# Spreading route rows pair by pair in slots, loading half the weights from ScalarE's queue and normalising ahead of the experts on ScalarE

## The chip, the cores and the metric

The kernel runs on one core of a Trainium2 chip. The metric is the device time in microseconds (us), the median of the runs shown.

## The reference, cut to what matters

```
x  = L0_attn_x                       # [4, 512, 128] f32
x1 = x + LN(attn(LN(x)))             # 16 heads of 8, band |q-k| <= 16, biases bq bk bv bo
x2 = LN(x1)
s  = softmax(x2 @ cls_w.T)           # 40 experts: 32 routed, 8 that return their input
w  = 2.5 * s on the top 6 of (s + bias), else 0
y  = x2 * sum(w[32:40]) + sum_e w[e] * (silu(x2 @ gate_e.T) * (x2 @ up_e.T)) @ down_e.T
out = x1 + LN(y)                     # LN without gain, eps 1e-5
```

All 512 tokens of a sequence go through all 32 routed experts; the weight w is zero where an expert was not picked.

## The kernel before

There are four sequences (NSEQ), and the work is a pipeline written out by hand. `run_steps` calls `step(a, b, late, early)` six times for each engine: sequence `a` is in attention, `b` goes from the heads to the routing, `early` is in the first half of its experts and `late` in the second half. I call these steps 0 to 5. Step 0 has only `a`; step 1 has `a`, `b` and the first eight pairs of `early`; steps 2 and 3 have all; step 4 has no `a`; step 5 has only `late`. A step has 16 slots, -8 to 7, of three phases each. In every slot one pair of experts is worked on: slots -8 to -1 take pairs 8 to 15 of `late`, slots 0 to 7 pairs 0 to 7 of `early`. Tables `PE_AT`, `ACT_AT`, `DVE_AT` and `POOL_AT` say in which slot and phase an engine does each other piece of work. An engine works strictly in the order of its own program, so a wait holds all that stands behind it.

A pair in slot s goes like this. TensorE (PE) makes gate and up (`gate_and_up`, six matmuls, L1001 to L1003), ScalarE (ACT) takes silu (L566), VectorE (DVE) multiplies by up (`gate_up`, L778), and one slot later GpSimd (POOL) multiplies by the route weights of the pair (`weigh`, L442), whose result PE contracts with the down weights at slot s+5 (`expert_down`, L1022). The gate has one PSUM bank, so the gate of a slot waits for the silu of the slot before. `gated` has 6 buffers (GB), `hidden` 4 (HB).

The route weights reach POOL through DRAM. `route_t` [32, 512] is stored to `route_dram` (`store_route`, L297) and read back with each row broadcast to 64 partitions into `route_wide`, a ring of 12 pairs. These reads (L307) are cut in chunks of 1, 1, 2, 4, 4, 4 pairs, two DMAs each: the first four chunks right after the store (`spread_route_first`), the last two after `spread_values` (`spread_route_last`).

All DMAs of the steady state are issued by SyncE (SP), in the order of a sequence: `load_x`, `load_x_again` (L321, waits for the heads to be turned), `part_queries_keys` (L279, 12 DMAs, waits for the low parts of queries and keys from POOL), the route store and first reads, `spread_values` (L288, 16 DMAs from `v_rows` to `v_own`), the last route reads, `store`, `keep`. `v_own` is what `mix_values` needs (L957, PE, first half at slot 7, second half at slot -8 of the next step). In step 0 the weights come in halves (`load_weights`, L345 and L347, 1.5 MB each): half 0 at the start, half 1 between `part_queries_keys(0)` and `spread_values(0)`.

The norm ahead of the experts: DVE adds the attention (`add_attention`), takes mean and variance of `x1` and signals; POOL raises the variance to -0.5 (`second_deviations`, L416); DVE makes `x2` with four tensor_scalars (`second_norm`, L665, called x in the rows), one per tile of 128 tokens. PE turns `x2` (`turn_x2`, L892 into score_ps), ACT copies it (`take_x2`, L546), and logits, softmax, top 6 and the route follow.

## Time and profile before

| | |
|---|---|
| median of 3 runs | 302.99 us (301.8 to 303.53) |
| the profiled execution | 301.13 us |
| its span, first to last instruction | 299.4 us |
| PE / DVE / ACT / POOL busy | 78% / 65% / 43% / 40% of the span |
| mean granted clock of TensorE | 0.922 |
| DMA | 31.10 MB, 104 GB/s on average |

The profile is of one execution. A busy time is the time in which the engine ran an instruction; what stands in square brackets behind a row is how long the engine had been idle before it and what released it. "issue" means that the profile shows nothing that the engine waited for. SP rows show only how long SP took to issue DMAs, not their landing.

### The profile page before, as it was taken

How to read it: one execution, taken by the hardware profiler on the slowest of the kernel's cores; microseconds unless marked ns; L12 is line 12 of the kernel's file. 1: busy time of each engine (PE TensorE's matmuls, PEld its weight loads, DVE VectorE, ACT ScalarE, POOL GpSimd, SP SyncE). 2: the span in 40 equal slices, each digit the busy share in tenths (PEclk: the TensorE clock that was granted, in tenths of full speed). 3: DMA queues.
4: the chain of work that ended last, by engine and by line, in shares of the span. 5: the costliest groups of instructions: out<-in, count | busy, mean ns of one | idle time of the engine just before them, and what ended most of it. 6: DMA issues, size and time to landing. Idle time of an engine off the chain costs nothing. (4 is left out here: it accounts for less than half of the span.)

```text
span 299.4 us, 5523 instructions
## 1 busy us (share of the span) xinstructions
PE 233.2 (78%) x2079; PEld 155.2 (52%) x2079; DVE 193.4 (65%) x497; ACT 128.3 (43%) x198; POOL 120.9 (40%) x126
## 2 busy tenths in 40 slices
PE   0673537648897599999976999999779789999960
PEld 0262436326564366666554766655457446656620
DVE  4168794558988237799696487996964783352330
ACT  1451241544386024751873357428733362342202
POOL 4020000340265137734336385353354734588513
PEclk9998578875998979999999899999999999999995
DMA  7926911113484930136768302285861004993001
GB/s 156 180 55 144 141 30 39 35 37 75 122 194 96 228 96 28 40 82 174 144 163 199 109 1 56 76 212 101 204 188 37 0 0 120 226 218 115 1 0 35
DMA packets 39789, 31.10 MB, mean 104 GB/s; under 512 B 16682, under 2 KB 30802, under 8 KB 39762
## 3 DMA queue, kind: packets, MB, share of 16 engines
q1 hardware_dynamic: 39186, 30.42, 43.9%
q0 software_dynamic: 144, 0.26, 0.6%
q8 instruction: 16, 0.26, 0.4%
q10 hardware_dynamic: 432, 0.07, 0.1%
q14 instruction: 11, 0.09, 0.1%
HBM read 22.98 MB, written 1.31 MB: 81 GB/s over the span
## 5 line engine op out<-in xcount | busy, mean ns | idle before, releaser
L442 POOL TENSOR_TENSOR pair_sb<-pair_sb,route_wide 128x512 f32<-128x512 f32 x64 | 81.8, 1284 | 83.9 <-DMA route_wide<-route_dram 37.4
L566 ACT ACTIVATE pair_sb<-gate_ps 128x512 f32<-128x512 f32 x64 | 38.3, 598 | 89.3 <-PE gate_ps L1003 88.8
L1022 PE MATMUL y_ps<-pair_sb,down_t 128*128 128x512 f32 x128 | 68.1, 619 | 0.0
L1001 PE MATMUL gate_ps<-x_hi,gu_hi 128*128 128x512 f32 x64 | 43.8, 685 | 7.3 <-ACT pair_sb L566 7.3
L778 DVE TENSOR_TENSOR pair_sb<-pair_sb,up_even 128x512 f32<-128x512 f32 x32 | 21.9, 684 | 24.5 <-ACT pair_sb L566 16.3
L778 DVE TENSOR_TENSOR pair_sb<-pair_sb,up_odd 128x512 f32<-128x512 f32 x32 | 21.8, 681 | 18.7 <-PE up_odd L1003 7.3
L1001 PEld LDWEIGHTS gate_ps<-x_hi,gu_hi 128*128 128x128 f32 x64 | 12.5, 196 | 26.1 <-ACT pair_sb L566 13.3
L1022 PEld LDWEIGHTS y_ps<-pair_sb,down_t 128*128 128x128 f32 x128 | 22.8, 195 | 5.9 <-issue 2.6
L1003 PE MATMUL gate_ps<-x_lo,gu_hi 128*128 128x512 f32 x64 | 25.5, 398 | 0.0
L400 POOL TENSOR_TENSOR x_rstd<-x_var,minus_half 128x4 f32<-128x4 f32 x4 | 4.1, 1017 | 52.8 <-DVE x_neg L660 52.8
L1002 PE MATMUL gate_ps<-x_hi,gu_lo 128*128 128x512 f32 x64 | 25.4, 397 | 0.0
L689 DVE TENSOR_REDUCE row_max<-score_ps 128x8 f32<-128x512 f32 x32 | 20.7, 683 | 2.2 <-PE score_ps L938 2.2
L538 ACT ACTIVATE probs<-probs 128x1024 f32<-128x1024 f32 x16 | 16.3, 1052 | 13.3 <-DVE probs L694 13.2
L934 PE MATMUL score_ps<-band_bf,ident_bf 128*128 128x512 bf16 x32 | 13.7, 428 | 10.0 <-DVE probs L694 7.1
L694 DVE TENSOR_TENSOR probs<-score_ps,row_max 128x512 f32<-128x512 f32 x32 | 20.6, 686 | 0.6
L700 DVE STREAM_TRANSPOSE probs_t<-probs 128x1024 f32<-128x1024 f32 x16 | 18.8, 1217 | 0.0
L1002 PEld LDWEIGHTS gate_ps<-x_hi,gu_lo 128*128 128x128 f32 x64 | 12.6, 196 | 9.3 <-issue 9.2
L679 DVE TENSOR_SCALAR q_own<-qk_parts,own_head 96x1024 f16<-96x1024 f16 x32 | 15.4, 541 | 0.2 <-DMA qk_parts<-qk_split 0.2
L938 PEld LDWEIGHTS score_ps<-qk_parts,q_own 96*128 96x128 f16 x256 | 12.9, 104 | 4.7 <-issue 1.7
L957 PE MATMUL work_b<-v_own,probs_t 128*32 128x36 f32 x512 | 7.4, 220 | 9.9 <-issue 9.9
L938 PE MATMUL score_ps<-qk_parts,q_own 96*128 96x64 f16 x256 | 14.1, 202 | 0.0
L1003 PEld LDWEIGHTS gate_ps<-x_lo,gu_hi 128*128 128x128 f32 x64 | 12.2, 191 | 2.9
(162 smaller groups left out, 423.6 us busy)
## 6 DMA issues: line engine op xcount, KB each, us to landing
route_wide<-route_dram SPq DMA_DIRECT2D x24, 512.0 KB, 8.3
qk_parts<-qk_split SPq DMA_DIRECT2D x48, 68.0 KB, 2.0
...
route_wide<-route_dram SPq DMA_DIRECT2D x16, 128.0 KB, 3.0
...
```

What stands on the lines that cost most here:

```text
L442: pool.tensor_tensor(hidden[:, p % HB, :], gated[:, n % GB, :], route_wide[:, n % RING, :], ALU.mult).then_inc(hidden_ready, 1)
L538: act.activation(probs[:, u, :], probs[:, u, :], ACT.Exp, scale=scale).then_inc(probs_ready, 1)
L566: act.activation(silu_sb[:, p % 2, :], gate_ps[:], ACT.Silu).then_inc(silu_ready, 1)
L689: last = dve.tensor_reduce(row_max[:, i], found(i), AX_X, ALU.max)
L694: dve.tensor_tensor(below, found(i), row_max[:, i].unsqueeze(2).broadcast_to([P, HALF, KW]), ALU.subtract).then_inc(shifted_ready, 1)
L700: dve.transpose(probs_t[:, hf, 2 * gp:2 * gp + 2, :], probs[:, u, :].rearrange("p (g c) -> p g c", g=2)).then_inc(probs_t_ready[hf], 1)
L778: dve.tensor_tensor(gated[:, n % GB, :], silu_sb[:, p % 2, :], up_ps[p % 2][:], ALU.mult).then_inc(gated_ready, 1)
L938: last = pe.matmul(score_ps[:, i, KW * b:KW * (b + 1)], q_own[:, 2 * gp + i, hf * HALF + b].rearrange("p h q -> p (h q)"), qk_parts[:, 1, ...
L1001: pe.matmul(ps, w_hi, a_hi, start=start, stop=False)
L1002: pe.matmul(ps, w_lo, a_hi, start=False, stop=False)
L1003: return pe.matmul(ps, w_hi, a_lo, start=False, stop=stop)
L1022: pe.matmul(y_ps[:], down_t[:, p, :], hidden[:, p % HB, :], start=(p == 0), stop=(p == PAIRS - 1)).then_inc(down_done, 1)
```

## The change

It has three parts.

1. `SP` gets the same slot structure as the other engines. The route reads become two DMAs per pair (`spread_route(e, p)`), each pair issued two slots ahead of the slot of its gate (AHEAD = 2), but pairs 0 to 2 together right after the store (AT_ONCE = 3). `spread_values` is cut in four pieces of four DMAs, at slots 0 to 3. The ring shrinks from 12 pairs to 8, and each slot of the ring has its own semaphore. `load_x` for the next sequence moves to slot 4; `x_again`, `parts`, `keep` and `store` have slots -7, -3, 7 and 7.
2. Half 1 of the weights is issued from ACT's queue, in slot 0 of step 0, and each half has its own semaphores.
3. `second_norm` moves from DVE (slot -5, phase 2) to ACT (slot -4, phase 0), as out = a_rstd * x1 + x1_shift. DVE adds one `negative_mean`, POOL one multiplication (x1_shift).

```diff
@@ -60,10 +60,9 @@
     NSTAGE = len(STAGES)
     GB, HB = 6, 4
     LAG = 5
-    RING = 12
-    CHUNK_ENDS = (1, 2, 4, 8, 12, 16)
-    CHUNKS = tuple(zip((0, *CHUNK_ENDS), CHUNK_ENDS))
-    CHUNKS_FIRST = 4
+    RING = 8
+    AHEAD = 2
+    AT_ONCE = 3
...
         route_out = sem("route_out")
-        route_in = [sem(f"route_in_{c}") for c in range(len(CHUNKS))]
+        route_in = [sem(f"route_in_{r}") for r in range(RING)]
...
@@ -232,14 +232,15 @@
         TURNED_SECOND = {-8: range(8, 12)}
 
 
+        SP_AT = dict(x_again=-7, parts=-3, values=(0, 1, 2, 3), x=4, keep=7, store=7)
         PE_AT = dict(mix_second=(-8, 2), turn_heads=(-7, 2), project=(-6, 0), turn_xn=(-6, 2), queries_keys=(-5, 1),
                      turn_x2=(-3, 0), logits=(-3, 1), values=(-1, 0), turn_route=(-1, 2),
                      scores=((1, 1), (2, 2), (3, 2), (4, 2)), turn_y=(6, 0), mix_first=(7, 1))
-        ACT_AT = dict(take_heads=(-7, 1), first_norm=(-7, 2), take_xn=(-6, 2), queries=(-5, 2), keys=(-4, 1),
+        ACT_AT = dict(take_heads=(-7, 1), first_norm=(-7, 2), take_xn=(-6, 2), queries=(-5, 2), second_norm=(-4, 0), keys=(-4, 1),
                       take_x2=(-3, 0), route_exp=(-2, 0), values=(-1, 0), take_route=(-1, 2), take_y=(4, 0),
                       exps=((3, 1), (4, 0), (6, 0), (6, 0)), tail_norm=(7, 2))
         DVE_AT = dict(divide=(-8, 2), first_statistics=(-8, 2), attention_statistics=(-6, 0), add_attention=(-5, 0),
-                      second_norm=(-5, 2), route_shift=(-3, 1), route_scores=(-2, 0), find_top=(-2, 0),
+                      route_shift=(-3, 1), route_scores=(-2, 0), find_top=(-2, 0),
                       weigh_experts=(-1, 0), queries_01=(-1, 1), queries_23=(0, 1),
                       shifts=((1, 1), (2, 2), (3, 2), (5, 0)), queries_23_first=(1, 2), tail_statistics=(6, 0),
                       probs=((5, 2), (6, 2), (6, 0), (7, 0)))
...
@@ -261,6 +262,17 @@
                 step(a, a - 1, a - 2, a - 1)
             step(None, NSEQ - 1, NSEQ - 2, NSEQ - 1)
             step(None, None, NSEQ - 1, None)
+
+        gu = w_gu[0:ROUTED].rearrange("(p e) (s i) h -> e i p s h", e=2, s=2)
+        down = w_down.rearrange("e h i -> h e i")
+        def load_weights(eng, half):
+            pairs = slice(HP * half, HP * (half + 1))
+            for e in range(2):
+                for s in range(2):
+                    eng.dma_start(gu_rows[half][INNER * e:INNER * (e + 1), :, s, :],
+                                 gu[e, :, pairs, s, :]).then_inc(gu_in[half], 16)
+            eng.dma_start(down_rows[half].rearrange("h p (e i) -> h (p e) i", e=2),
+                         down[:, 2 * HP * half:2 * HP * (half + 1), :]).then_inc(down_in[half], 16)
 
...
-            def spread_values(a):
+            def spread_values(a, c):
 
                 sp.wait_ge(v_rows_ready, 2 * (a + 1))
-                for c in range(4):
-                    rows, n = slice(QB * c, QB * (c + 1)), len(range(c, NC, 4))
-                    for h in range(HPG):
-                        sp.dma_start(v_own[QB * h:QB * (h + 1), c:NC:4, h, :],
-                                     v_rows[rows, 0:n, HG * h:HG * (h + 1), :].rearrange("k n g d -> k n (g d)")
-                                     ).then_inc(v_own_in, 16)
+                rows, n = slice(QB * c, QB * (c + 1)), len(range(c, NC, 4))
+                for h in range(HPG):
+                    sp.dma_start(v_own[QB * h:QB * (h + 1), c:NC:4, h, :],
+                                 v_rows[rows, 0:n, HG * h:HG * (h + 1), :].rearrange("k n g d -> k n (g d)")
+                                 ).then_inc(v_own_in, 16)
 
             def store_route(b):
 
                 sp.wait_ge(route_t_ready, b + 1)
-                for c in range(len(CHUNKS)):
-                    at_least(sp, route_in[c], 32 * b)
+                for r in range(RING):
+                    at_least(sp, route_in[r], 32 * (PAIRS // RING) * b)
                 sp.dma_start(route_dram, route_t[:]).then_inc(route_out, 16)
                 sp.wait_ge(route_out, 16 * (b + 1))
 
-            def spread_route(b, c):
-
+            def spread_route(e, p):
+
+                n = e * PAIRS + p
                 rows = route_dram.rearrange("(p e) t -> e p t", e=2)
-                begin, end = CHUNKS[c]
-                at = (PAIRS * b + begin) % RING
-                at_least(sp, hidden_ready, PAIRS * b + end - RING)
-                for e in range(2):
-                    sp.dma_start(route_wide[INNER * e:INNER * (e + 1), at:at + end - begin, :],
-                                 rows[e, begin:end].partition_broadcast(INNER)).then_inc(route_in[c], 16)
-
-            def spread_route_first(b):
-                store_route(b)
-                for c in range(CHUNKS_FIRST):
-                    spread_route(b, c)
-
-            def spread_route_last(b):
-                for c in range(CHUNKS_FIRST, len(CHUNKS)):
-                    spread_route(b, c)
+                at_least(sp, hidden_ready, n + 1 - RING)
+                for half in range(2):
+                    sp.dma_start(route_wide[INNER * half:INNER * (half + 1), n % RING, :],
+                                 rows[half, p:p + 1].partition_broadcast(INNER)).then_inc(route_in[n % RING], 16)
 
...
-            load_weights(0)
+            load_weights(sp, 0)
             for dst, src in ((wo_sb, Wo), (bv_sb, bv.rearrange("(p a) -> p a", a=1)), (cls_sb, cls_w),
                              (bo_wide, bo.partition_broadcast(P)), (cls_bias_sb, cls_bias.partition_broadcast(P))):
                 sp.dma_start(dst[:], src).then_inc(back_in, 16)
             part_queries_keys(0)
-            load_weights(1)
             sp.wait_ge(dve_consts, DVE_SETS)
-            spread_values(0)
+            for c in range(4):
+                spread_values(0, c)
             load_x(1)
-            load_x_again(0)
-            part_queries_keys(1)
-            spread_route_first(0)
-            spread_values(1)
-            spread_route_last(0)
-            keep(0)
+
+            def step(a, b, late, early):
+                for slot in SLOTS:
+                    at = slot + AHEAD
+                    if at < 0 or at >= AT_ONCE:
+                        e, p = pair_of(at, late, early)
+                        if e is not None:
+                            spread_route(e, p)
+                    if early is not None and slot == 0:
+                        store_route(b)
+                        for p in range(AT_ONCE):
+                            spread_route(early, p)
+                    if a is not None and slot == SP_AT["parts"]:
+                        part_queries_keys(a)
+                    if a is not None and slot in SP_AT["values"]:
+                        spread_values(a, SP_AT["values"].index(slot))
+                    if b is not None and slot == SP_AT["x_again"]:
+                        load_x_again(b)
+                    if a is not None and a + 1 < NSEQ and slot == SP_AT["x"]:
+                        load_x(a + 1)
+                    if late is not None and slot == SP_AT["store"]:
+                        store(late)
+                    if b is not None and slot == SP_AT["keep"]:
+                        keep(b)
+
+            step(1, 0, None, 0)
             for a in range(2, NSEQ):
-                load_x(a)
-                load_x_again(a - 1)
-                part_queries_keys(a)
-                spread_route_first(a - 1)
-                spread_values(a)
-                spread_route_last(a - 1)
-                store(a - 2)
-                keep(a - 1)
-            load_x_again(NSEQ - 1)
-            spread_route_first(NSEQ - 1)
-            spread_route_last(NSEQ - 1)
-            store(NSEQ - 2)
-            keep(NSEQ - 1)
-            store(NSEQ - 1)
+                step(a, a - 1, a - 2, a - 1)
+            step(None, NSEQ - 1, NSEQ - 2, NSEQ - 1)
+            step(None, None, NSEQ - 1, None)
             sp.wait_ge(out_done, 16 * (NSEQ + 1))
...
 
             def second_deviations(b):
                 pool.wait_ge(x1_var_ready, b + 1)
-                pool.tensor_tensor(a_rstd[:], a_var[:], minus_half[:], ALU.pow).then_inc(x1_rstd_ready, 1)
+                ordered(pool.tensor_tensor(a_rstd[:], a_var[:], minus_half[:], ALU.pow))
+                pool.tensor_tensor(x1_shift[:], x1_neg[:], a_rstd[:], ALU.mult).then_inc(x1_rstd_ready, 1)
...
@@ -434,9 +435,7 @@
 
             def weigh(e, p):
                 n = e * PAIRS + p
-                for c, (begin, end) in enumerate(CHUNKS):
-                    if p == begin:
-                        pool.wait_ge(route_in[c], 32 * (e + 1))
+                pool.wait_ge(route_in[n % RING], 32 * (n // RING + 1))
                 pool.wait_ge(gated_ready, n + 1)
                 at_least(pool, down_done, n + 1 - HB)
...
+            def second_norm(b, a):
+                act.wait_ge(x1_rstd_ready, b + 1)
+                if a is not None:
+                    act.wait_ge(xn_turned, a + 1)
+                normalise(x2, lambda j: x1[:, j, :], a_rstd, x1_shift, x2_ready)
...
+                            if at == ACT_AT["second_norm"]:
+                                second_norm(b, a)
...
                     if a is not None and b is None:
+                        if slot == 0:
+                            load_weights(act, 1)
...
                 ordered(statistics(a_stats, a_moments, lambda j: x1[:, j, :]))
-                with_eps(a_var, a_moments).then_inc(x1_var_ready, 1)
-
-            def second_norm(b, a):
-                dve.wait_ge(x1_rstd_ready, b + 1)
-                if a is not None:
-                    dve.wait_ge(xn_turned, a + 1)
-                normalise(x2, x1, a_moments).then_inc(x2_ready, 1)
+                with_eps(a_var, a_moments)
+                negative_mean(x1_neg, a_moments).then_inc(x1_var_ready, 1)
...
-                            if at == DVE_AT["second_norm"]:
-                                second_norm(b, a)
...
-                        pe.wait_ge(gu_in, 64 if n == 0 else 128)
+                        pe.wait_ge(gu_in[2 * n // GU_TURNS], 64)
...
-                pe.wait_ge(x2_ready, b + 1)
+                pe.wait_ge(x2_ready, TILES * (b + 1))
```

On SP, around the store of the route in step 1, where `parts`, the store, the route reads and the values of sequence 1 follow each other, the order before was

```order
L279 DMA qk_parts<-qk_split 32x2x544 x12
L297 DMA route_dram<-route_t 32x512
L307 DMA route_wide<-route_dram 64x512 x4
L307 DMA route_wide<-route_dram 64x2x512 x2
L307 DMA route_wide<-route_dram 64x4x512 x2
L288 DMA v_own<-v_rows 32x5x36 x4
L288 DMA v_own<-v_rows 32x4x36 x12
L307 DMA route_wide<-route_dram 64x4x512 x4
L332 DMA carry_kept<-carry_kept 128x1028
L271 DMA x_sb<-in_L_attn_x 128x4x128
```

and is now

```order
L308 DMA route_dram<-route_t 32x512 [waits route_t_ready]
L317 DMA route_wide<-route_dram 64x512 [waits route_out]
L317 DMA route_wide<-route_dram 64x512 x5
L299 DMA v_own<-v_rows 32x5x36 [waits v_rows_ready]
L299 DMA v_own<-v_rows 32x5x36 x3
L317 DMA route_wide<-route_dram 64x512 x2
L299 DMA v_own<-v_rows 32x4x36 [waits v_rows_ready]
L299 DMA v_own<-v_rows 32x4x36 x3
L317 DMA route_wide<-route_dram 64x512 x2
L299 DMA v_own<-v_rows 32x4x36 [waits v_rows_ready]
L299 DMA v_own<-v_rows 32x4x36 x3
L317 DMA route_wide<-route_dram 64x512 x2
```

Four more values and the rest of the pairs follow: ahead of the last value stand now 12 route reads, where 8 stood.

On ACT, in slots -5 to -3 of step 2, where queries, silu (into pair_sb), keys and the copy of x2 (into heads_t) stood before as

```order
L515 ACTIVATE qk_split<-work_b,bq_sb 128x512
L516 ACTIVATE q_f<-work_b,bq_sb 128x512
L566 ACTIVATE pair_sb<-gate_ps 128x512
L520 ACTIVATE qk_split<-work_a,bk_sb 128x512
L521 ACTIVATE k_f<-work_a,bk_sb 128x512
L546 ACTIVATE heads_t<-score_ps 128x512
```

there is now

```order
L514 ACTIVATE qk_split<-work_b,bq_sb 128x512
L515 ACTIVATE q_f<-work_b,bq_sb 128x512
L498 ACTIVATE x<-carry_kept,x_shift,a_rstd 128x128 x4
L571 ACTIVATE pair_sb<-gate_ps 128x512
L519 ACTIVATE qk_split<-work_a,bk_sb 128x512
L520 ACTIVATE k_f<-work_a,bk_sb 128x512
L551 ACTIVATE heads_t<-score_ps 128x512
```

The four norms stand ahead of the silu and of the keys of that slot.

## Rows read from the trace of the kernel before

**Rows 1.** Busy time per engine in step 2: us, busy (instructions), PE clock, DMA share, GB/s

```profile
98.00:157.00 59.00, 51.85 (x385) 33.69 (x378) 42.34 (x111) 29.21 (x42) 25.92 (x23) 0.96 0.50 117
```

**Rows 2.** Timeline of step 0 around the mixing of values: start, duration, [idle before]

```profile
38.89 4.61 DVE L700 STREAM_TRANSPOSE probs_t<-probs 128x1024 f32<-128x1024 f32 x4
...
45.36 2.15 PE L957 MATMUL work_a<-v_own,probs_t 128*32 128x36 f32 x128 [4.97 <-DMA v_own<-v_rows]
...
50.10 0.52 PE L957 MATMUL work_b<-v_own,probs_t 128*32 128x36 f32 x35 [1.71 <-issue]
```

**Rows 3.** The norm on DVE in steps 2 and 4, and who waits for it

```profile
119.25 2.93 DVE L665 TENSOR_SCALAR x<-carry_kept,a_moments,a_rstd 128x128 f32<-128x128 f32 x4 [0.53 <-POOL a_rstd L416]
...
122.23 0.66 PE L892 MATMUL score_ps<-table_sb,x 128*128 128x128 f32 x4 [0.63 <-DVE x L665]
...
234.91 2.04 DVE L665 TENSOR_SCALAR x<-carry_kept,a_moments,a_rstd 128x128 f32<-128x128 f32 x4 [0.53 <-POOL a_rstd L416]
...
237.01 0.66 PE L892 MATMUL score_ps<-table_sb,x 128*128 128x128 f32 x4 [1.94 <-DVE x L665]
```

**Rows 4.** Second half of the mixing in steps 1 to 3, and DMA share (columns as Rows 1)

```profile
105.12 1.61 PE L957 MATMUL work_b<-v_own,probs_t 128*32 128x36 f32 x111 [3.96 <-issue]
...
164.10 1.90 PE L957 MATMUL work_b<-v_own,probs_t 128*32 128x36 f32 x111 [2.35 <-issue]
...
222.34 1.16 PE L957 MATMUL work_b<-v_own,probs_t 128*32 128x36 f32 x111 [1.92 <-issue]
...
102.00:104.00 2.00, 0.00 (x0) 0.00 (x0) 0.39 (x1) 0.00 (x0) 0.00 (x0) 1.00 1.10 232
```

**Rows 5.** SP's route reads and values in step 1, and the mixing that follows

```profile
77.16 5.05 SPq L307 DMA_DIRECT2D route_wide<-route_dram  x8
...
82.25 11.20 SPq L288 DMA_DIRECT2D v_own<-v_rows  x16
...
95.93 2.15 PE L957 MATMUL work_a<-v_own,probs_t 128*32 128x36 f32 x128
```

**Rows 6.** Step 4: route reads, POOL, ACT and PE behind them

```profile
248.85 11.69 SPq L307 DMA_DIRECT2D route_wide<-route_dram  x12
...
262.62 2.53 POOL L442 TENSOR_TENSOR pair_sb<-pair_sb,route_wide 128x512 f32<-128x512 f32 x2 [3.34 <-DMA route_wide<-route_dram]
...
266.72 1.65 ACT L499 ACTIVATE tail_sb<-tail_sb,y_shift,y_rstd 128x128 f32<-128x128 f32 x4 [1.59 <-POOL y_shift L448]
...
268.90 0.50 PE L1001 MATMUL gate_ps<-x_hi,gu_hi 128*128 128x512 f32 x1 [0.62 <-ACT pair_sb L566]
```

**Rows 7.** SP in step 0: start us, duration us, what it issued

```profile
17.66 7.75 SPq L279 DMA_DIRECT2D qk_parts<-qk_split  x12
...
25.45 2.69 SPq L345 DMA_DIRECT2D carry_kept<-in_L_ffn_gate_up_proj  x4
...
28.90 15.04 SPq L288 DMA_DIRECT2D v_own<-v_rows  x16
```

**Rows 8.** DMA share and rate late in step 0, columns as Rows 1

```profile
36.00:38.00 2.00, 2.00 (x17) 1.72 (x15) 1.70 (x3) 0.66 (x1) 0.00 (x0) 0.50 0.14 20
```

**Rows 9.** SP's route reads and the mixing in step 2

```profile
134.13 5.63 SPq L307 DMA_DIRECT2D route_wide<-route_dram  x8
...
157.71 1.31 PE L957 MATMUL work_a<-v_own,probs_t 128*32 128x36 f32 x128
```

**Rows 10.** DMA issues of single pairs: count, KB, median us to landing

```profile
route_wide<-route_dram SPq DMA_DIRECT2D x16, 128.0 KB, 3.0
```

**Rows 11.** ACT in step 2, slots -4 and -3

```profile
120.10 0.60 ACT L566 ACTIVATE pair_sb<-gate_ps 128x512 f32<-128x512 f32 x1 [1.15 <-PE gate_ps L1003]
...
122.93 0.60 ACT L546 ACTIVATE heads_t<-score_ps 128x512 f32<-128x512 f32 x1 [1.08 <-PE score_ps L892]
```

**Rows 12.** Instructions of L665 and L499: count, duration ns min/median/max

```profile
L665 DVE TENSOR_SCALAR x<-carry_kept,a_moments,a_rstd x16: 333/336/1309, 61.4 to 236.6; 128x128 f32<-128x128 f32 x16
...
L499 ACT ACTIVATE x<-x_sb,x_shift,x_rstd x16: 477/480/494, 7.7 to 171.2; 128x128 f32<-128x128 f32 x16
```

26 lines of the change are left out of this document (6 added, 20 removed).

## The prediction

> **What bounds the kernel now.** I read first the busy times of one full step, then the chain and the waits of TensorE (PE) stage by stage, and then the queues that these waits point to. In step 2 PE is busy for 51.85 of 59 us at a mean granted clock of 0.96 [rows 1]; the next engine, VectorE, has 42.34. So the middle of the kernel is bound by PE, and only what removes or adds an idle gap of PE counts there. GpSimd's waits for route rows are the longest that a DMA causes, but a pair's weighing has four slots until PE contracts it, so most of them cost nothing. What counts is five gaps. In step 0 PE stands 4.97 us before the first mixing, for `v_own` [rows 2]. In steps 2 to 4 it stands before it can turn x2 [rows 3]. In the second half of each mixing it stands in the middle of a run of equal matmuls, with nothing that it waited for ("issue") [rows 4]. In step 1 the values land just ahead of their use [rows 5]. In step 4 it stands for a silu that is late behind the route reads [rows 6].
>
> **Part 1, half 1 of the weights leaves SP: -3.3 us.** SP is done with the parts at 25.41, spends until 28.90 on the five weight DMAs, and then 15.04 on the 16 values, done at 43.94; the mixing starts at 45.36, 1.4 us after the last issue [rows 2, 7]. Without the weights the values start 3.45 earlier. They are limited by their issue: with a DMA share of 0.14 [rows 8] SP still took that long, while in step 1 the same 16 take 11.20, or 0.70 each [rows 5]. So they are done between 25.45 + 11.2 + 1.4 = 38.1 and 25.45 + 15.04 + 1.4 = 41.9. What is late next is DVE: its four transposes run from 38.89 to 43.50 [rows 2], 1.15 each, and the first half of the mixing needs two, at 41.2. The start moves from 45.36 to 41.3 in the good case, and in the other to 41.9. The second half cannot start before 43.5, and VectorE then has work of its own up to the division, so of 4.1 and 3.5 I take 3.3. The bounds: nothing, if the weights, now on a second queue, hold up parts and values as long as they did in SP's; 4.1 at most. ScalarE pays five issues in a gap ahead of its first exponential, which waits for DVE anyway: nothing. If the parts land late beside the weights, all of step 0's scores shift with them; that is inside the lower bound.
>
> **Part 2, SP in slots: +1.0 in step 1, -0.6 in step 4, nothing else directly.** The bytes are the same; the DMAs for routes go from 12 to 32 a sequence. A route DMA takes SP 5.05 / 8 = 0.63, a value 0.70 [rows 5]. Ahead of the last value now stand 12 route DMAs instead of 8. In step 1: start at 77.16, then 12 x 0.63 + 16 x 0.70 = 18.8, landed at 97.4 (with the same 1.4), against a mixing at 95.93 [rows 5]. That is a wait of 1.5, where there was none. The start of this stage moves with the norm by 0.3, for both. Part of the wait is given back, since PE has an "issue" gap of 3.96 right behind it [rows 4] that does not have to move in full: 1.0, with bounds 0 and 1.5. In step 2 the same sum gives 134.13 + 18.8 + 1.4 = 154.3 against 157.71 [rows 9]: 3.4 to spare, nothing, and step 3 is alike. The reads of a later pair wait for `hidden` of eight pairs before, which is long done; pair 10 now stands behind `store`, and its weighing comes some slots later. Pair 0 takes the same way as before (store, wait, read), so its wait stays. In step 4, the wait of 3.34 for the chunk with pairs 4 and 5 [rows 6] goes: pair 4 is issued by 248.85 + 10 x 0.63 = 255.2 and landed, at 3.0 for a single pair [rows 10], by 258.2, against 262.62. Behind that wait stand the deviations of the tail, the tail norm on ScalarE at 266.72, the silu, and PE's 0.62 at 268.90 [rows 6]: -0.6, bounds 0 and -0.6, since PE is full otherwise.
>
> The burst of 2 MB after the values (four DMAs of 64x4x512 f32, 512 KB each) is gone too. It ran while PE stood in its "issue" gaps: 3.96, 2.35 and 1.92 us in steps 1 to 3, with a DMA share of 1.10 at 102 to 104 us, against 1.71 in step 0 with the DMAs nearly idle [rows 2, 4, 8]. The profile does not say what these gaps are; that they grow with the transfers suggests that PE's own instructions come by DMA. Down to step 0's value steps 2 and 3 would give 0.64 + 0.21 = 0.85; if the gaps end a fixed time after the burst does, they could vanish, 4.27. I take 2.0, nearer to the row. In step 1 SP runs without a pause up to and past the mixing, so I leave its gap.
>
> **Part 3, the norm on ScalarE: -1.0.** On VectorE the four instructions take 2.93 in step 2 and 2.04 in step 4 [rows 3], on ScalarE the same shape takes 1.65 [rows 6]. Added ahead are one small tensor_scalar on VectorE and one small multiplication on GpSimd. No row shows these two; the one power on GpSimd that stands between the engines now costs VectorE 0.53 with its signals [rows 3]. Two more small instructions that change no engine I take at 0.36 together, an estimate between 0 and 2 x 0.53. In step 2: 119.25 + 0.36 + 1.65 = 121.26 instead of 122.18. PE was free at 122.23 - 0.63 = 121.60 [rows 3], so it gains the 0.6; but silu and keys of the slot now stand behind the norm, 120.10 to 121.85 before [rows 11], 121.26 to 123.0 now, and the copy of x2 comes at 123.0 where it was at 122.93. The logits were not waited for, by half a microsecond, so 0.5 stays: twice, steps 2 and 3. In step 1 the same gives 0.3, which the later keys (by 2 us, and with them the parts and VectorE's own queries) take back: 0. In step 4: 234.91 + 2.01 = 236.9, as before, and the silu behind it delays the next gate: +0.1, taken as 0. Bounds for the part: -1.9 (three times 0.63) and +1.0, if the keys hold the chain of the scores.
>
> VectorE is the slower of the two here although single instructions of this norm took 0.333 at least and 1.309 at most, while ScalarE's took 0.477 to 0.494 [rows 12]; the slow ones lie where GpSimd works. The Trainium skill, "ScalarE: Activation LUTs", Rules for kernel authors, speaks against the move: additions and multiplications belong on VectorE. At VectorE's shortest the move would cost 4 x (0.48 - 0.333) = 0.6 a norm instead of gaining. The trace disagrees with the rule in this place: 2.93 against 1.65.
>
> **The sum.** -3.3 + 1.0 - 0.6 - 2.0 - 1.0 = -5.9 against the profiled execution's 301.13, whose span is 299.4: 295.2. The median of the runs shown is 302.99, 1.9 above it, so the same sum from there is 297.1; I say 297.5.
>
> **The rivals.** (A) The second queue gives little, because DMAs of one queue hold up the other's: part 1 gives 1.0, and the result is 2.3 higher, 299.8. For it: the first value DMA took far longer than the rest behind the weights (15.04 against 11.20 for all). Against: the values need few bytes. The Trainium skill, "DMA: Bandwidth & Descriptors", Issuing engines are not separate DMA queues, says that a second issuer saves only issue time; by that, the gain of part 1 is at most the 3.45 that SP spent.
> (B) **Slower: SP's queue becomes the bound.** In steps 1 to 3 it issues 28 DMAs between the store and the last value. If each took x longer, step 1 would lose 28x and steps 2 and 3 28x - 3.4 each. At x = 0.15 that is 6 and eats the gain; at 0.94 a DMA, as in step 0 (15.04 / 16), x is 0.24 for the values and 0.31 for the routes, some 7.6 for all: 7.6 + 2 x 4.2 = 16.0, so 313. For it: SP has no slack in step 1. Against: 0.63 and 0.70 held there beside full DMAs.
> (C) No change within the error: the gap of PE in the mixing has nothing to do with the burst (+2.0), the waits of step 1 are paid in full, with VectorE late for its own queries (+1.5), and the norm gives nothing (+1.0): 302.
> (D) The skill's rule on the norm holds: +1.0 and 4 x 0.6 = 2.4 on the sum, 300.9.
>
> **Chances.** The forecast (294 to 300) 0.55, A 0.17, B 0.12, C 0.11, D 0.05. A measurement can tell about 0.5% here, 1.5 us. Forecast, A and half of D are faster by more: 0.74. C and the rest of D and some of B are within: 0.14. The rest of B: 0.12. The range is 292.5 (the gaps vanish, the norm gives 1.9) to 303.5 (C's upper end).
>
> **What would show it.** First mixing of step 0 at 41 to 42 us; values of step 1 waited for by about 1 us at the mixing, and in steps 2 and 3 not at all; x2's four activations 1.65 us; PE's "issue" gaps in steps 2 and 3 below 1.7; no wait of GpSimd for pairs 4 and 5 in step 4. The prediction is wrong if the first mixing still starts after 44, if PE waits for `v_own` in steps 2 and 3, or if the issue of a DMA by SP takes over 0.75.

## The result and the profile after

The changed kernel takes 291.04 us (289.34 to 292.12, four runs) against 303.26 for the kernel before: a ratio of 0.9607, 95% interval 0.9539 to 0.9675, some 12 us less. That is faster, as forecast, but the time lies below the range: the forecast had 5.5 us. On another chip the changed kernel gave 290.33 against 303.41, ratio 0.9583 (0.9523 to 0.9643). The ratios leave disturbed runs out, the medians do not. Single runs of the kernel before spread over 297 to 310 us.

The timeline of PE after, at the places of [rows 2, 3, 4, 5]: start, duration, in brackets the idle time before it and what ended it.

```profile
43.38 2.15 PE L952 MATMUL work_a<-v_own,probs_t 128*32 128x36 f32 x128 [0.92 <-DVE probs_t L702]
...
48.17 0.52 PE L952 MATMUL work_b<-v_own,probs_t 128*32 128x36 f32 x35 [1.04 <-issue]
...
61.57 1.11 PE L887 MATMUL score_ps<-table_sb,x 128*128 128x128 f32 x4 [4.12 <-ACT x L498]
...
77.35 0.47 PE L929 MATMUL score_ps<-band_bf,ident_bf 128*128 128x512 bf16 x1 [1.88 <-DVE probs L696]
...
95.12 2.15 PE L952 MATMUL work_a<-v_own,probs_t 128*32 128x36 f32 x128
...
100.04 1.31 PE L952 MATMUL work_b<-v_own,probs_t 128*32 128x36 f32 x128
...
114.95 0.60 PE L887 MATMUL score_ps<-table_sb,x 128*128 128x128 f32 x4
```

```profile
150.68 1.50 PE L952 MATMUL work_a<-v_own,probs_t 128*32 128x36 f32 x128
...
155.23 1.17 PE L952 MATMUL work_b<-v_own,probs_t 128*32 128x36 f32 x111 [0.32 <-issue]
...
170.60 0.66 PE L887 MATMUL score_ps<-table_sb,x 128*128 128x128 f32 x4 [0.43 <-ACT x L498]
...
206.47 1.44 PE L952 MATMUL work_a<-v_own,probs_t 128*32 128x36 f32 x128
...
210.29 1.31 PE L952 MATMUL work_b<-v_own,probs_t 128*32 128x36 f32 x128
...
225.64 0.65 PE L887 MATMUL score_ps<-table_sb,x 128*128 128x128 f32 x4 [2.43 <-ACT x L498]
```

The three gaps of [rows 4] are what is missing. Where PE stood for 3.96, 2.35 and 1.92 us behind the 17th matmul of the second half, it now runs all 128 in one piece (100.04 and 210.29), or stands 0.32. (A gap is the time in which PE has nothing to run and waits for nothing that the profile shows, the rows' "issue".) Cut at the start of each mixing, the end of its second half and the turn of x2, the two profiled executions differ like this (us, spans of 299.4 and 287.5; the rows for it are those above and [rows 2 to 5]):

| stretch | before | after | difference |
|---|---|---|---|
| start to first mixing | 45.36 | 43.38 | -1.98 |
| to x2 of step 1 | 18.93 | 18.19 | -0.74 |
| to the mixing of step 1 | 31.64 | 33.55 | +1.91 |
| the three mixings, steps 1 to 3 | 26.20 | 17.08 | -9.12 |
| their ends to x2, steps 2 to 4 | 43.91 | 41.84 | -2.07 |
| x2 to the next mixing, steps 2 and 3 | 70.97 | 71.60 | +0.63 |
| x2 of step 4 to the end | 62.39 | 61.86 | -0.53 |

Behind the first of the gaps PE ran at the lower of its two clock levels for a while in the kernel before (granted clock 0.50, first row, from 106 to 108 us): its first gate matmul after the mixing of step 1 took 1.40 us there and 0.80 in the changed kernel. The mean granted clock of step 2 was 0.96 [rows 1] and that of step 3 was 0.97; both are 1.00 now (second and third row; columns as in [rows 1]).

```profile
106.00:108.00 2.00, 2.00 (x51) 1.41 (x41) 0.78 (x2) 0.00 (x0) 0.00 (x0) 0.50 0.44 125
```

```profile
98.00:155.00 57.00, 54.29 (x532) 35.50 (x531) 43.62 (x116) 33.47 (x52) 29.71 (x29) 1.00 0.43 122
155.00:211.00 56.00, 52.74 (x572) 34.59 (x573) 43.62 (x116) 32.87 (x51) 30.00 (x31) 1.00 0.41 117
```

### The profile page after: what moved, and what is told of

Read it like the earlier page. It is cut to its first block, busy times and chain, and to the rows that moved or that the text cites. A ratio compares the mean times of both kernels' runs of the same rounds, so it can differ in the third digit from the quotient of the medians.

```text
span 287.5 us, 5615 instructions
## 1 busy us (share of the span) xinstructions
PE 232.1 (81%) x2079; PEld 155.4 (54%) x2079; DVE 183.4 (64%) x485; ACT 134.0 (47%) x214; POOL 121.5 (42%) x130
## 4 chain that ended last, share of the span: by engine, by line
PE 38%; DVE 22%; ACT 14%; issue 8%; SPq 6%; POOL 6%; DMA 5%; POOLq 1%; DVEq 0%; ACTq 0%
PE y_ps L1017 11%; SPq L291 5%; DVE row_max L691 4%; PE gate_ps L996 3%; PE gate_ps L998 3%; PE gate_ps L997 3%; DVE pair_sb L775 3%; ACT x L498 2%; DMA qk_parts<-qk_split 2%; DVE probs L696 2%; ACT pair_sb L571 2%; ACT L571 2%; ACT probs L537 2%; DVE q_own L681 2%; DVE probs_t L702 2%
## 5 line engine op out<-in xcount | busy, mean ns | idle before, releaser
L1017 PE MATMUL y_ps<-pair_sb,down_t 128*128 128x512 f32 x128 | 66.7, 608 | 0.0
L997 PE MATMUL gate_ps<-x_hi,gu_lo 128*128 128x512 f32 x64 | 25.7, 401 | 0.0
L929 PE MATMUL score_ps<-band_bf,ident_bf 128*128 128x512 bf16 x32 | 14.3, 446 | 10.3 <-DVE probs L696 8.2
L537 ACT ACTIVATE probs<-probs 128x1024 f32<-128x1024 f32 x16 | 16.3, 1052 | 13.2 <-DVE probs L696 13.1
L933 PEld LDWEIGHTS score_ps<-qk_parts,q_own 96*128 96x128 f16 x256 | 13.7, 109 | 5.1 <-issue 2.4
L933 PE MATMUL score_ps<-qk_parts,q_own 96*128 96x64 f16 x256 | 15.1, 209 | 0.0
L998 PE MATMUL up_odd<-x_lo,gu_hi 128*128 128x512 f32 x32 | 12.9, 403 | 0.0
```

The lines of the kernel that those rows point to most:

```text
L537: act.activation(probs[:, u, :], probs[:, u, :], ACT.Exp, scale=scale).then_inc(probs_ready, 1)
L933: last = pe.matmul(score_ps[:, i, KW * b:KW * (b + 1)], q_own[:, 2 * gp + i, hf * HALF + b].rearrange("p h q -> p (h q)"), qk_parts[:, 1, ...
L997: pe.matmul(ps, w_lo, a_hi, start=False, stop=False)
L998: return pe.matmul(ps, w_hi, a_lo, start=False, stop=stop)
L1017: pe.matmul(y_ps[:], down_t[:, p, :], hidden[:, p % HB, :], start=(p == 0), stop=(p == PAIRS - 1)).then_inc(down_done, 1)
```

## Where the gaps come from

PE's program is not in the engine as a whole: the profile shows a DMA queue of kind "instruction" with 16 packets of 0.02 MB. Cut into windows of a quarter of a microsecond, the transfers show when each packet ran. The row of the packet in the mixing of step 1, before (window 102.00 to 102.25) and after (96.50 to 96.75); columns are packets, MB and share of the 16 DMA engines:

```profile
q8 instruction: 1, 0.02, 31.4%
```

```profile
q8 instruction: 1, 0.02, 22.9%
```

| | mixing starts | packet starts | PE goes on | gap |
|---|---|---|---|---|
| before, step 0 | 45.36 | 47.75 | 50.10 | 1.71 |
| before, step 1 | 95.93 | 102.00 | 105.12 | 3.96 |
| before, step 2 | 157.71 | 161.25 | 164.10 | 2.35 |
| before, step 3 | 216.39 | 219.25 | 222.34 | 1.92 |
| after, step 0 | 43.38 | 45.75 | 48.17 | 1.04 |
| after, step 1 | 95.12 | 96.50 | | none |
| after, step 2 | 150.68 | 152.75 | 155.23 | 0.32 |
| after, step 3 | 206.47 | 207.50 | | none |

The packet times are the starts of windows of 0.25 us, so a packet began up to 0.25 later than it says. In every row with a gap PE goes on 2.4 to 3.1 us after its packet began; in the two rows without one, the packet began over 3 us before PE came to the 18th matmul (100.4 and 210.6). With the burst of 2 MB in front, the packet of the same place of the program comes 2.9 to 6.1 us after the mixing has started, without it 1.0 to 2.1 (steps 1 to 3). Theory F is then: the packet waits behind the transfers that SP has queued, and PE runs dry. Its rivals: the gaps belong to the bytes that move at that time, however cut; or to the program's order (theory G).

A gap outlasts the burst. In step 2 of the kernel before the burst ran out while the packet ran, and PE stood until 164.10 with the DMA engines idle for a microsecond in between (share of DMA, the last but one column):

```profile
161.00:161.50 0.50, 0.50 (x14) 0.14 (x15) 0.00 (x0) 0.41 (x1) 0.50 (x1) 1.00 0.73 143
161.50:162.00 0.50, 0.25 (x17) 0.16 (x17) 0.44 (x1) 0.00 (x0) 0.50 (x1) 1.00 0.18 45
162.00:163.00 1.00, 0.00 (x0) 0.00 (x0) 0.94 (x3) 0.00 (x0) 1.00 (x2) 1.00 0.00 0
```

The 2.4 to 3.1 us behind the packet are there with or without a burst; what the burst does is to make the packet late.

The Trainium skill, "Advanced Engine Details and Errata", ISA Cache, gives blocks of 16 KB, 256 instructions each, and the trace comes near it: 2079 matmuls and 2079 weight loads in 16 packets are 260 each. The Trainium skill, "DMA: Bandwidth & Descriptors", Queues, rings and completion order, has every DMA engine go round its queues packet by packet, by which a packet of another queue would not stand behind a whole backlog. The runs below speak for a wait behind the backlog; when PE asks for a packet no run shows.

## The experiments

### One part alone

The other parts are undone by the diff shown. Only the semaphores of the weights, one set for each half, stay as in the changed kernel everywhere.

> Only the slots of SP (part 2) on the kernel before. Theory F (a 16 KB packet of PE's own instructions waits behind the data transfers, and PE stands until some 2.5 to 3 us after that packet): the three gaps named issue in steps 1 to 3 shrink below 0.5 us, and the kernel gains 8 to 10 us of the 12.2 (303.3 to about 294). Rival G (the gaps are the price of SP's or GpSimd's route waits and go only together with the other parts): the gaps stay above 1.7 and the gain is below 3 us.

Measured: 296.23 against 304.25, ratio 0.9812 (0.9763 to 0.9861), so 5.7 us by the ratio and 8.0 by the medians. All of 128 matmuls in one piece in steps 1 and 2, a gap of 0.20 in step 3: it is the slots that remove the gaps. The gain is less than theory F had, since two waits stand where the gaps were:

```profile
96.52 1.30 PE L956 MATMUL work_a<-v_own,probs_t 128*32 128x36 f32 x128 [2.15 <-DMA v_own<-v_rows]
...
100.21 1.45 PE L956 MATMUL work_b<-v_own,probs_t 128*32 128x36 f32 x128
...
118.72 0.66 PE L891 MATMUL score_ps<-table_sb,x 128*128 128x128 f32 x4 [3.28 <-DVE x L664]
```

The first is the wait for the values that the prediction had in this place (forecast 1.5, here 2.15). The second is that for x2: 3.28 us here, 1.89 in step 3, against 0.63 in both steps before ([rows 3] for step 2).

> Only half 1 of the weights from ACT's queue (part 1). Theory: the first mixing starts where VectorE's transposes end, at 41.5 to 43.5 instead of 45.36, so 2 to 3.5 us less. Rival: the 1.35 us by which the first scores came later in the changed kernel (26.09 against 24.74) come from this part, and then the gain is below 2.3 us; otherwise the scores start at 24.7 and the gain is above 3.

Measured: 304.68 against 304.25 by medians, ratio 0.9927 (0.9872 to 0.9982). First mixing at 43.11, so 2.25 earlier; gaps 3.43, 2.52 and 3.13. The rival on the later scores falls: they start at 25.7 to 26.0 in kernels without this part too (slots_only 25.98, norm_only 25.71), since PE waits 2.76 for the bias (`bv_wide`) there. That wait changes from run to run: 1.21 and 1.70 in two profiles of the kernel before, 2.76 and 1.62 in two of the changed one.

> Only the norm on ScalarE (part 3). Theory: x2 is turned 0.5 to 2 us earlier against the stage before it in steps 2 to 4, and the later keys take back in step 1 what was won there: 0.5 to 2 us less in all. Rival: the part is worth nothing or costs up to 1 us, because the parts of queries and keys come later in step 1 and VectorE waits for them.

Measured: 306.43, ratio 1.0118 (1.0050 to 1.0185). A miss for the theory: alone, the part costs 2 us by the medians and 3.6 by the ratio. In the profile, which is of a run of 308.54 us, x2 is not waited for in steps 2 and 3, but the gaps behind it are 4.88, 2.98 and 2.69, so what PE gains ahead of its packet it spends in front of it; and in step 1 it waits 1.82 for the probabilities.

### The burst moved, put back and cut

The two loads named here move up from behind the burst, so that `load_x_again` holds it back:

```diff
                 spread_values(a)
+                load_x(a + 1); load_x_again(a)
                 spread_route_last(a - 1)
```

> The kernel before with every DMA, byte and instruction kept; only the four last route reads of a sequence (2 MB) are issued after the second half of the mixing, behind the read that waits for the turned heads. Theory F: PE's instruction packet finds idle rings, the gaps in steps 1 to 3 (3.96, 2.35, 1.92) fall below 0.6 and the time by 7 to 9 us, less what GpSimd's later route rows cost. Rival G (the gaps come with the number or kind of DMAs, or from something in PE's program): gaps and time stay within 1 us of before.

Measured: 329.56, ratio 1.0875 (1.0794 to 1.0956). The gaps are gone, as theory F has it, all three:

```profile
94.61 1.31 PE L959 MATMUL work_a<-v_own,probs_t 128*32 128x36 f32 x128
...
98.30 1.31 PE L959 MATMUL work_b<-v_own,probs_t 128*32 128x36 f32 x128
...
125.49 1.11 PE L894 MATMUL score_ps<-table_sb,x 128*128 128x128 f32 x4 [10.96 <-DVE x L667]
```

The time went the other way by 25 us, for a reason that the expectation named and gave no price: GpSimd waits for the rows of pair 8 with the deviations of the norm queued behind it (8.64 us, first row below), then for the kept carry, and x2 comes 10.96, 11.82 and 8.25 us late.

```profile
112.08 1.27 POOL L444 TENSOR_TENSOR pair_sb<-pair_sb,route_wide 128x512 f32<-128x512 f32 x1 [8.64 <-DMA route_wide<-route_dram]
113.31 1.00 POOL L411 TENSOR_TENSOR a_rstd<-a_var,minus_half 128x4 f32<-128x4 f32 x1
117.89 0.20 POOL L414 TENSOR_TENSOR carry_kept<-a_moments,a_rstd 128x4 f32<-128x4 f32 x1 [3.58 <-DMA carry_kept<-carry_kept]
```

Then the burst was put back into the changed kernel, as copies that nothing reads:

```diff
+                        if slot == SP_AT["values"][-1]:
+                            for part in range(4):
+                                sp.dma_start(burst_dram[part], w_gu[4 * part:4 * part + 4])
```

> The changed kernel with 2 MB of useless DRAM copies (four DMAs of 512 KB, in a buffer that nothing reads) issued behind the last values of sequences 1 to 3, where the kernel before had its burst; the result is untouched. Theory F: PE's instruction packet is late again, the gaps named issue come back with 2 to 5 us each behind the 17th matmul of the second half (0, 0.32 and 0 us in the changed kernel), each ends 2.3 to 3 us after the packet, and the time rises by 6 to 12 us, to 297 to 303. Rival G (the gaps went with the new order of the program, not with the transfers): the gaps stay below 0.5 and the time rises by less than 3 us.

Measured: 298.09, ratio 0.9802 (0.9717 to 0.9887), 7 us above the changed kernel. The place is as theory F says, the size below it: 1.70 and 0.67 in steps 2 and 3, ending 2.9 and 2.5 us after their packets, and none in step 1. The packets came 2.5 to 2.9 us after the mixing had started instead of 1.0 to 2.1: late, but less so than behind the real burst, and in step 1 just in time. So most of the 7 us are waits of another kind: 4.87 us of VectorE for the parts of the queries in step 0, before any of the copies, and 3.95 for x2 in step 4. This run alone does not settle the matter.

To see whether a gap is tied to PE's own stream, eight transposes that nobody needs were put at the start of PE's program, where it is idle:

```diff
+            for _ in range(8):
+                pe.transpose(y_ps[:, 0:P], table_sb[:], ident)
             run_steps(pe, step)
```

> The kernel before with eight more transposes of the table at the start of PE's program, in the 9 us in which PE waits for its first work (a weight load and a matmul each, 16 instructions). Theory F: the gaps are tied to a place in PE's instruction stream, so they come eight matmuls earlier: behind the 9th matmul of the second half instead of the 17th in steps 1 to 3, behind the 85th instead of the 93rd in step 0. Rival (a gap that something outside PE's stream sets: a semaphore, the buffers, the burst itself): the place in the program stays where it was, or moves by time and not by eight.

Measured: 300.50 in one run. The gap comes behind the 85th matmul in step 0, exactly eight earlier, and behind the 10th instead of the 17th in steps 1 to 3, seven earlier.

```profile
46.60 1.41 PE L957 MATMUL work_b<-v_own,probs_t 128*32 128x36 f32 x85
49.02 0.59 PE L957 MATMUL work_b<-v_own,probs_t 128*32 128x36 f32 x43 [1.01 <-issue]
...
98.34 0.32 PE L957 MATMUL work_b<-v_own,probs_t 128*32 128x36 f32 x10
100.47 1.23 PE L957 MATMUL work_b<-v_own,probs_t 128*32 128x36 f32 x118 [1.81 <-issue]
```

Nothing outside PE was moved, so the gaps sit at a boundary of its instruction stream. The packets came 2.9, 4.0 and 3.1 us after the mixings of steps 1 to 3 had started, late as in the kernel before. That it is seven and not eight in the later steps is not explained.

The kernel before was profiled a second time:

> The kernel before once more, for a second profile on another chip: which of its numbers repeat. Theory F: the three gaps named issue stand again behind the 17th matmul, each ends 2.3 to 3.3 us after PE's instruction packet, and their lengths may differ by a microsecond or two from 3.96, 2.35 and 1.92, since they depend on what stands ahead of the packet. VectorE's copy of bv_wide is waited for 2.8 us, as in all kernels measured since, not 1.2: then the scores of step 0 start at 25.5 to 26 here too, and the 1.35 us that the changed kernel seemed to lose there were none of its doing.

Measured: 305.62, gaps of 2.31, 2.90 and 2.35. The wait for `bv_wide` is a miss: 1.70, and the scores of step 0 start at 24.89; that it is a matter of the run is shown by the second profile of the changed kernel (1.62, scores at 24.94). Step 1 is the odd one: a gap shorter by 1.65 than in the first profile, and yet the stretch from the start of the mixing to x2 longer, 27.7 against 26.3. PE has a second gap there, of 1.27 at 110.71, again 2.5 us after the next packet, and waits 2.74 for x. Where the wait for x comes from VectorE shows; the load of x for the next sequence stands behind the same burst, and landed 13.2 us after its issue:

```profile
103.68 0.36 DVE L706 RECIPROCAL denom_inv<-work_b 128x32 f32<-128x32 f32 x1 [2.28 <-PE work_b L957]
104.08 0.42 DVE L707 TENSOR_TENSOR heads_out<-work_b,denom_inv 128x256 f32<-128x256 f32 x1
111.12 0.87 DVE L649 BATCH_NORM_STATS2 x_stats<-x_sb 128x6 f32<-128x128 f32 x4 [6.62 <-DMA x_sb<-in_L_attn_x]
```

So in step 1 there are two victims. (In step 2 SP issues the load of x some 10 us after the burst, behind the store of `out`, and it lands in 3.8 and 3.6 us.) Each alone was taken away:

```diff
                 spread_values(a)
+                load_x(a + 1)
                 spread_route_last(a - 1)
```

> The kernel before with the load of the next sequence (x_sb) issued ahead of the four last route reads instead of behind them and behind the copy of the carry. Theory X (the 2 MB have a second victim: x_sb, issued behind them and landed 11 us later, waited for by VectorE 0.56 us in one profile of the kernel before and 6.62 us in the other): that wait goes in steps 1 to 3, the gaps named issue stay at 1.9 to 5 us, and the time falls by 1 to 3 us. Rival: PE's instruction packet is the only victim, the time stays within 1 us of before.

Measured: 304.44 against 305.04, ratio 1.0037 (0.9942 to 1.0132). The wait for x_sb is gone in all steps, the gaps are 4.83, 3.39 and 2.44, and the time is the same: the rival is right that nothing is gained, though x_sb was waited for and no longer is. The single runs lie between 297 and 312, so a gain of 1 us would not be seen.

```diff
-                    sp.dma_start(route_wide[..., at:at + end - begin, :], rows[e, begin:end]...)
+                    for p in range(begin, end):
+                        sp.dma_start(route_wide[..., at + p - begin, :], rows[e, p:p + 1]...)
```

> The kernel before with the same 2 MB at the same place of SP's program, in 16 DMAs of one pair (128 KB) instead of four of 512 KB. SP needs some 0.63 us for each, 10 us in all, about as long as the transfers take (2 MB at 220 GB/s), so little is queued ahead of anything. Theory F in its form that the packet waits for what is queued ahead of it: the gaps in steps 1 to 3 fall below 1.5. Rival (it is the bytes in flight around the mixing, however cut): the gaps stay at 2 to 4. In both, x_sb is issued 7 us later and VectorE waits for it 5 us and more in step 1, so the time need not fall: 298 to 305.

Measured: 304.16, ratio 1.0192 (1.0097 to 1.0287). The same 2 MB at the same place of the program, in 16 issues over 11.25 us, leave no gap at all in steps 1 to 3:

```profile
96.50 2.15 PE L963 MATMUL work_a<-v_own,probs_t 128*32 128x36 f32 x128 [0.87 <-DMA v_own<-v_rows]
...
102.67 1.31 PE L963 MATMUL work_b<-v_own,probs_t 128*32 128x36 f32 x128
...
116.49 1.11 PE L898 MATMUL work_a<-table_sb,x 128*128 128x128 f32 x4 [6.26 <-ACT x L505]
```

```profile
95.12 11.25 SPq L313 DMA_DIRECT2D route_wide<-route_dram  x16
106.42 0.59 SPq L338 DMA_DIRECT2D carry_kept<-carry_kept  x1
107.05 1.42 SPq L271 DMA_DIRECT2D x_sb<-in_L_attn_x  x1
```

The packets began 1.5, 1.5 and 1.9 us after the mixings had started, in time each time. Nearly the same moved meanwhile: 199 GB/s from 98 to 100 us, where the first of these packets ran, against 232 beside the late one of the kernel before [rows 4]. But the DMA engines had a share of 0.58 there instead of 1.10. So it is what is queued that holds the packet, more than the rate at which bytes move. The time did not fall since x_sb is issued at 107.05 and PE stands 6.26 for x. Both edits together:

> The kernel before with both edits of the last two runs together: the 2 MB in 16 DMAs of 128 KB, and x_sb issued ahead of them. Theory F: neither victim is left, no gap named issue above 1 us in steps 1 to 3 and no wait for x_sb, and the time falls by 5 to 9 us, to 295 to 299, as the slots alone do (0.981). Rival: the bytes cost the same wherever they stand, something else is late next (the second copy of x, the carry), and the time stays within 2 us of before.

Measured: 295.78 against 304.06 by medians (8.3 us), ratio 0.9878 (0.9816 to 0.9941, so 3.7 us). The kernel is faster, against the rival, but by how much within 2 to 8 us this comparison does not say. In the profile, of the fastest of its runs (span 288.5), there is no gap in steps 1 to 3 and no wait for x_sb. And the same in the changed kernel, in place of its slots:

> The changed kernel with the old order of SP put back (ring of 12, chunks, all values in one piece), but with the last chunks in 16 DMAs and x_sb ahead of them; the weights from ACT's queue and the norm on ACT stay. If the slots are worth only what they keep from queueing in front of PE's packet and x_sb, this kernel is within 2 us of the changed one: 290 to 293. If the slots pay in another way as well (the wait of 3.34 in step 4, the ring), it is 2 to 4 us slower: 293 to 295.

Measured: 290.04 (288.07 to 293.55), ratio 0.9715 (0.9611 to 0.9819); the changed kernel had 290.33 and 291.04, ratios 0.9583 and 0.9607. By medians they are alike, by ratios the slots may be ahead by a per cent, and the intervals overlap. The profile has no gap in steps 1 to 3. The order in slots is one way to keep SP's queue shallow around the mixing, two loops and a moved line are another.

### The norm and the weights inside the changed kernel

> The changed kernel with the norm back on VectorE. Theory N (the norm is worth more beside the slots than alone, since with the gaps gone PE reaches the turn of x2 earlier and waits there for VectorE, whose four instructions take 3.75 us beside GpSimd): PE waits 1.5 to 3.5 us before x2 in steps 2 and 3, and the time is 2 to 4 us above the changed kernel, 293 to 295. Rival: as predicted, 1 us; or, as the norm alone on the kernel before (+3.6), the changed kernel gets faster without it, below 290.

Measured: 294.31, ratio 0.9691 (0.9596 to 0.9786): 3.3 us by medians, 2.6 by the ratios (their intervals overlap). The time is as theory N has it; the waits for x2 in steps 2 and 3, 0.59 and 1.60 against none and 0.43 in the changed kernel, are less than it said. The price is in the instructions of VectorE beside GpSimd; those of slots_only, and ScalarE's in the changed kernel (minimum, median, maximum in ns):

```profile
L664 DVE TENSOR_SCALAR x<-carry_kept,a_moments,a_rstd x16: 334/1168/1303, 60.2 to 231.8; 128x128 f32<-128x128 f32 x16
```

```profile
L498 ACT ACTIVATE x<-carry_kept,x_shift,a_rstd x16: 477/479/493, 59.9 to 225.1; 128x128 f32<-128x128 f32 x16
```

The instructions of VectorE come in two kinds: 332 to 348 ns, or 1167 and more. All of the long kind ran beside an instruction of GpSimd for 88% of their time or more. The median went from 336 [rows 12] to 1168, but that overstates it: seven of the 16 are of the long kind in the kernel before and nine in slots_only, three instead of two of the four in steps 2 and 3. It isn't the missing gaps that bring the third: the kernel with the 2 MB in pieces and x_sb early has no gaps either, seven of the long kind, and waits for x2 of 0.64 in steps 2 and 3. Beside the slots GpSimd's work lies otherwise; which piece of it is in the way was not looked into. ScalarE's four ran beside GpSimd too and took no longer for it. The Trainium skill, "Advanced Engine Details and Errata", VectorE Performance Modes, says that VectorE's second port to SBUF is shared with GpSimd, so that GpSimd and instructions of VectorE that use both ports block each other; these rows agree, without showing the port.

> The changed kernel with half 1 of the weights back on SP. Theory: the first mixing starts 1 to 2 us later, by v_own, and all behind it shifts by as much or a little more in step 1, where the values are then waited for: +1.5 to +3 us, 292.5 to 294. Rival: step 0 is hidden by slack in step 1: below +1.

Measured: 290.99, ratio 0.9619 (0.9567 to 0.9672): no difference to the changed kernel, a miss. Read together, the ratios suggest that the parts have no price of their own. The norm costs 1.2% alone, gains 1.9% on top of the slots (0.9812 to 0.9619) and 0.8% on top of slots and weights (0.9691 to 0.9607). The weights gain 0.7% alone, 1.2% on top of the slots, and 0.1% on top of slots and norm. Each of these ratios has an interval of 0.5 to 1% to either side, so the small ones are not settled; that the norm turns from a cost into a gain is.

Why did the weights bring nothing here? The first mixing does start at 45.32, 1.9 later than in the first profile of the changed kernel and 1.0 later than in the second (44.30). But the part brings a wait of its own, which the first profile hardly shows: VectorE for the parts of the queries. From the second profile of the changed kernel, then that of the version without the part:

```profile
23.22 1.66 DVE L681 TENSOR_SCALAR q_own<-qk_parts,own_head 96x1024 f16<-96x1024 f16 x4
...
30.91 1.67 DVE L681 TENSOR_SCALAR q_own<-qk_parts,own_head 96x1024 f16<-96x1024 f16 x4 [2.70 <-DMA qk_parts<-qk_split]
```

```profile
23.84 1.66 DVE L680 TENSOR_SCALAR q_own<-qk_parts,own_head 96x1024 f16<-96x1024 f16 x4
...
28.75 1.66 DVE L680 TENSOR_SCALAR q_own<-qk_parts,own_head 96x1024 f16<-96x1024 f16 x4
```

The wait was 0.16, 0.40, 1.04, 1.14, 2.70 and 4.87 us in six of the eight profiles with the weights issued from ScalarE's queue at this place, two of them of the changed kernel itself, and absent in the other two (keys_first and tile_by_tile). There is none in the profiles looked at with the weights on SP. The parts issued from 24 to 34 us landed in 4.2 us instead of 2.0:

```profile
qk_parts<-qk_split SPq DMA_DIRECT2D x3, 68.0 KB, 4.2
```

```profile
qk_parts<-qk_split SPq DMA_DIRECT2D x3, 68.0 KB, 2.0
```

```diff
                         if slot == 0:
+                            act.wait_ge(qk_parts_in[HG // 2 - 1], 16 * 2 * PARTS)
                             load_weights(act, 1)
```

> The changed kernel with one wait more: ScalarE issues half 1 of the weights only once the twelve parts of sequence 0 have landed, some 4 us later, in a stretch in which it has nothing else to do. Theory W (the weights on the second queue hold up the parts: they land in 4.2 to 4.8 us instead of 2.0, and VectorE waits 0.2 to 4.9 us for the second half of them): that wait is gone, the first mixing starts at 41.5 to 43.3, and the median falls by 0.5 to 1.5 us, to 289 to 290.5. Rival: the weights only move on to the values, and the mixing waits for v_own: no change.

Measured: 289.10 (287.48 to 291.74), ratio 0.9514 (0.9458 to 0.9569). The wait is gone, the parts land in 2.1 us, and the first mixing starts at 41.95. By medians that is 1.2 to 1.9 us below the changed kernel, as theory W has it; the intervals of the two ratios still overlap.

### A faster version

ScalarE's keys ahead of the norm in step 1:

```diff
-                            if at == ACT_AT["keys"]:
+                            if at == ((-5, 2) if late is None and b is not None else ACT_AT["keys"]):
                                 keys(a)
```

> The changed kernel with ScalarE's keys ahead of the norm in step 1 alone. Theory: in step 1 the parts are issued 1.5 to 2 us earlier (63.96 in the changed kernel), VectorE no longer waits 1.04 for them nor PE 1.88 for the probabilities at 77.35, and the mixing starts up to 1.5 us earlier, then bound by the values: 0.8 to 1.5 us less, 289.5 to 290.2. Rival: the values (last issue at 92.4) hold the mixing at the old time: no change.

Measured: 289.36 (287.33 to 290.95), ratio 0.9568 (0.9507 to 0.9629); the wait for the probabilities is 0.73 instead of 1.88. The time is 1.0 to 1.7 us below the changed kernel by medians, which the intervals don't settle. The next has this and PE's turns tile by tile:

```diff
                 for j in range(TILES):
+                    pe.wait_ge(signal, done + j + 1)
                     last = pe.transpose(ps[:, P * j:P * (j + 1)], src[:, j, :], ident)
```

> The changed kernel once more, on the same chip as the next one: 289 to 292, and the place from which the next is measured.

> The changed kernel with the keys ahead of the norm in step 1, and PE turning x and x2 tile by tile, each as soon as ScalarE has signalled it (the changed kernel waits for all four). Theory: the turn ends at most one tile behind ScalarE, so in steps 1 and 4 (turn of 1.11 and 0.66 us) the chain to the route is 0.5 to 0.9 us shorter, as is the first turn of steps 0 and 1; with the keys 2 to 3.5 us below the changed kernel on the same chip, 287 to 289. Rival: what is won ahead of the scores is lost again at the values of step 1 and by the gap of step 2: within 1 us of the kernel with the keys alone.

Measured on one chip: 290.33 and 288.36 (286.02 to 290.35), ratios 0.9583 and 0.9511 (0.9448 to 0.9573). x2 of step 4 is waited for 0.96 instead of 2.57. The intervals of the two overlap a little.

> The same wait in the version with the keys ahead of the norm in step 1 and the turns tile by tile: 287 to 288.5, the fastest of all, if theory W holds; as that version without the wait (288.4) if not.

Measured: 287.80 (284.43 to 289.61), ratio 0.9426 (0.9366 to 0.9485): the fastest version by median, but by no more than 0.6 us over the version without the wait, measured on another chip. So theory W is neither borne out nor refuted here: the profile of the version without the wait showed no wait of VectorE for the parts to begin with, and this one has the first mixing at 43.47 instead of 42.52 and waits 1.68 us for the values in step 1.

## Why the prediction was off

The direction was right, the size not, and one term carries nearly all of it.

- **The "issue" gaps: -2.0 forecast, -7.9 measured.** This is the step that failed, a term of the sum that was sized too small. The three gaps went from 8.23 us together to 0.32, the three mixings around them lost 9.1, and the lower clock behind the first gap had cost another 1.1 in the stretch behind it. The prediction guessed the cause rightly (PE's instructions come by DMA, and wait behind the burst) and named 4.27 as the case in which the gaps vanish, but took 2.0 "nearer to the row", and left step 1 out because SP issues without a pause there. A queue of SP that is busy with small DMAs is not a full one: the gap of 3.96 in step 1 went as well. What does matter is whether the packet finds large transfers in front of it, as burst_in_pieces shows. The prediction also counted the idle time alone: from the end of the mixing of step 1 to the turn of the heads PE took 3.42 us (106.73 to 110.15) and takes 2.28 (101.35 to 103.63), the same work at a lower and at a higher clock.
- **Part 1, -3.3: measured -1.98** in the profile at its own place, -1.06 in the second profile (44.30), and nothing in the medians of the kernel without it. The transposes of VectorE were named as next, and they are ([0.92 <-DVE probs_t] at 43.38). Two things shift them: the bias that comes 1.65 later, which is the run's and not the change's, and the parts held up by the weights, which stood in the text as a lower bound of nothing gained.
- **SP in slots, +1.0 in step 1 for the values: 0.** All three parts share it: the slots alone do wait 2.15 for the values, but with the two other parts x2 comes earlier and with it the store, at 72.32 instead of 75.52, while the scores come later. Step 1 did lose 1.2 in the end (-0.74 and +1.91 in the table), near the 1.0 of the sum, but mostly by the late keys (PE's wait of 1.88 for the probabilities): that is luck. GpSimd's wait of 3.34 in step 4 is gone, and the stretch from x2 of step 4 to the end has -0.53 where -0.6 was forecast.
- **The norm, -1.0:** of the 2.07 between the mixings and x2, 1.14 are the clock, so 0.9 is left. That this matches the forecast is in part luck: it is -0.8 and -0.7 in steps 2 and 3, where 0.5 each was said, and +0.5 in step 4, where nothing was. And against the changed kernel without it the norm is worth 2.6 to 3.3, and alone on the kernel before it costs 2 to 4 us (ratio 1.0118). Parts were added up as if each had a price of its own. In step 1 the later keys take back more than is gained: PE waits 1.88 for the probabilities, and the stretch behind x2 is 1.9 longer, against a gain of 0.7 before it. In the second profile of the changed kernel that stretch is 0.9 longer, so this varies.
- **The rivals.** A second queue that holds up the first (A) is real, with VectorE's wait for the parts as its place; the slower one (B) is not, since SP's issues in step 1 cost 0.62 for a route read (six in 3.75) and 0.65 for a value (four in 2.59). (D), that the norm is the dearer on ScalarE, does not hold beside the slots; alone, the norm did cost time, but by the later keys and the packet, with ScalarE's instructions at 477 to 495 ns as forecast.
- **The range** was to reach 292.5 by the gaps of two steps vanishing and a norm of 1.9; by the prediction's own terms these give 293.9 (297.1 - 2.3 - 0.9), and the rest of the way has no term. With -9.1 in the place of -2.0 its sum gives 290.0 on the median.
